# Adding the residual in a gated recurrent layer: by VectorE or by an accumulating transfer

### What does this kernel compute?

```python
xn = _layernorm(x)
# recurrent part: s_t = a*s_{t-1} + (1-a)*xn_t, then a dense layer, plus a 5-tap depthwise convolution
s = S @ W.T + b + conv5(xn) + conv_b
# gate: three cycles, each with a four-layer network tf = net(out)
out = xn
for _ in range(3):
    coupling = 0.1 + adaptive_range * (0.7 * gf + 0.3 * net(out) - 0.5) * 2.0
    out = out + coupling * twist(out)       # twist: a signed permutation of the four feature blocks
g = silu(out)
x = x + s * g                               # the line that the change is about
```

### What does the change do?

`finish` writes the product of `Gb` and `sret` straight into `xr`, and no longer adds. The load of `x` into `xr` by SyncE is gone. In its place GpSimd issues, once the product is there, a transfer of the same megabyte from HBM that adds onto what stands in `xr`; SyncE stores `xr` once that has landed. VectorE now waits for the store of two tiles before, since it writes the buffer itself.

```diff
@@ sync
-                if k < NT:
-                    if k < 2:
-                        sync.wait_ge(s_z, NT)
-                    else:
-                        sync.wait_ge(s_out[k % 2], 16 * (k // 2))
-                    sync.dma_start(out=xr[k % 2][:], in_=xt[k]).then_inc(s_xr[k % 2], 16)
-                if k >= 1:
-                    sync.wait_ge(s_fin, k)
+                if k >= 1:
+                    sync.wait_ge(s_xr[(k - 1) % 2], 16 * ((k - 1) // 2 + 1))
                     sync.dma_start(out=yt[k - 1], in_=xr[(k - 1) % 2][:]).then_inc(s_out[(k - 1) % 2], 16)
@@ gpsimd
+            def add_residual(k):
+
+                pool.wait_ge(s_fin, k + 1)
+                pool.dma_start(out=xr[k % 2][:], in_=xt[k], accum_op=ALU.add).then_inc(s_xr[k % 2], 16)
+
             for k in range(1, NT):
                 halo(k)
+                add_residual(k - 1)
+            add_residual(NT - 1)
@@ vector, finish(k)
-                dve.tensor_mul(out=Gb[:], in0=Gb[:], in1=sv_[k % 2][:]).then_inc(s_f2, 1)
-                dve.wait_ge(s_f2, k + 1)
-                dve.wait_ge(s_xr[k % 2], 16 * (k // 2 + 1))
-                dve.tensor_add(out=xr[k % 2][:], in0=Gb[:], in1=xr[k % 2][:]).then_inc(s_fin, 1)
+                if k >= 2:
+                    dve.wait_ge(s_out[k % 2], 16 * (k // 2))
+                dve.tensor_mul(out=xr[k % 2][:], in0=Gb[:], in1=sv_[k % 2][:]).then_inc(s_fin, 1)
```

More of the change, by code:

```diff
@@ L233, in build_nc @@
         s_tg = sem("s_tg")
-        s_f2 = sem("s_f2")
         s_fin = sem("s_fin")
```

### Where does the old version spend its time?

How to read it: one execution, slowest core, us unless ns; L and a number is a source line. 1 busy time by engine, 2 the same in 40 slices (tenths; PEclk the granted TensorE clock), 3 DMA queues, 4 the chain that set the end, 5 groups by cost and what they waited for, 6 DMA issues and landing times.

```text
span 864.9 us, 16564 instructions; the slowest of 8 cores (853.7 to 864.9 us)
## 1 busy us (share of the span) xinstructions
PE 719.6 (83%) x5916; PEld 571.8 (66%) x5916; DVE 655.4 (76%) x932; ACT 543.0 (63%) x1078; POOL 62.0 (7%) x113
## 2 busy tenths in 40 slices
PE   0123579958999999999999999999999999999940
PEld 0000153425888888888888888888888888888820
DVE  3214646424689898989899898989898999898766
ACT  1000053114687878787969797877878787879551
POOL 6000110200001010101010010101010101010000
PEclk9975799977999999999999999999999999999965
DMA  8991374220031313131213223131313131220211
GB/s 197 257 201 64 114 238 167 78 110 1 2 111 49 111 49 112 50 110 50 111 49 111 75 86 107 59 139 64 111 49 111 50 111 50 111 99 2 99 49 49
DMA packets 20222, 81.35 MB, mean 94 GB/s; under 512 B 2736, under 2 KB 5808, under 8 KB 14000
## 3 DMA queue, kind: packets, MB, share of 16 engines
q1 hardware_dynamic: 14944, 75.55, 24.8%
q0 software_dynamic: 5200, 4.75, 3.8%
HBM read 68.20 MB, written 16.81 MB: 98 GB/s over the span
## 4 chain that ended last, share of the span: by engine, by line
PE 72%; DMA 10%; ACT 6%; DVE 6%; issue 4%; SPq 1%; ACTq 0%; POOL 0%; DVEq 0%; POOLq 0%
PE pb L802 20%; PE pb L832 13%; PE pb L778 10%; PE pb L790 10%; PE pb L835 8%; PE pb L812 5%; PE pb L767 4%; DMA Gb<-x_n 4%; DMA scr_stats<-mrT 3%; DMA xn<-x_n 2%; DMA xr<-x_n 2%; DVE bnst L547 1%; PE pb L820 1%; ACT h L409 1%; ACT h L422 1%
## 5 line engine op out<-in xcount | busy, mean ns | idle before, releaser
L802 PE MATMUL pb<-h,w2b 128*128 128x256 bf16 x1536 | 182.6, 278 | 18.1 <-ACT h L409 16.5
L802 PEld LDWEIGHTS pb<-h,w2b 128*128 128x128 bf16 x1536 | 151.0, 99 | 45.1 <-issue 25.4
L409 ACT ACTIVATE h<-pre,svec_s 128x256 bf16<-128x256 f32 x256 | 116.0, 521 | 48.0 <-DVE pre L633 45.9
L832 PE MATMUL pb<-svb,wtsb 128*128 128x256 bf16 x1024 | 132.7, 272 | 1.9 <-issue 1.4
L778 PE MATMUL pb<-xnb,w1b 128*128 128x256 bf16 x1024 | 124.7, 274 | 0.0
L832 PEld LDWEIGHTS pb<-svb,wtsb 128*128 128x128 bf16 x1024 | 98.9, 98 | 17.6 <-issue 6.2
L778 PEld LDWEIGHTS pb<-xnb,w1b 128*128 128x128 bf16 x1024 | 99.7, 97 | 15.3 <-issue 0.9
L416 ACT ACTIVATE h<-pb,svec_s 128x256 bf16<-128x256 f32 x192 | 78.6, 471 | 38.4 <-PE pb L802 36.5
L835 PE MATMUL pb<-xnb,diag 128*128 128x256 bf16 x640 | 91.0, 272 | 0.0
L790 PE MATMUL pb<-xnb,w1b 128*128 128x256 bf16 x512 | 87.3, 272 | 0.0
L585 DVE TENSOR_TENSOR_SCAN scanb<-a_s,carry,xn 128x256 f32<-128x256 f32 x128 | 83.8, 725 | 0.0
(11 more groups left out here) (101 smaller groups left out, 992.9 us busy)
## 6 DMA issues: line engine op xcount, KB each, us to landing
xn<-x_t SPq DMA_DIRECT2D x16, 1024.0 KB, 4.8
xr<-x_t SPq DMA_DIRECT2D x16, 1024.0 KB, 8.2
y_t<-xr SPq DMA_DIRECT2D x16, 1024.0 KB, 3.9
xr<-x_n SPq DMA_DIRECT2D x7, 1024.0 KB, 8.2
sret<-w_ret_t SPq DMA_DIRECT2D x4, 1024.0 KB, 26.8
MR<-scr_stats SPq DMA_DIRECT2D x16, 256.0 KB, 6.1
Zb<-x_n SPq DMA_DIRECT2D x3, 1024.0 KB, 9.9
Gb<-x_n SPq DMA_DIRECT2D x3, 1024.0 KB, 11.3
```

The lines of the kernel that those rows point to most:

```text
L409: act.activation(out=h1[0][:, 2 * j + m, :], in_=pre[:, n % 4, m, :], func=AF.Gelu, bias=svec[:, SV_B1 + 2 * j + m:SV_B1 + 2 * j + m + 1]) ...
L802: i = pe.matmul(out=bank[:, m * TT:(m + 1) * TT], lhsT=w2b[:, cc, e * P:(e + 1) * P], rhs=h1[c == 0][:, cc, :], start=(cc == 0), stop=(cc ...
L832: pe.matmul(out=o, lhsT=wtsb[:, c, e * P:(e + 1) * P], rhs=svb[:, c, :], start=(c == 0), stop=False)
```

### How long did it take before?

| what | before |
|---|---|
| device time, median of 3 runs | 863.8 us |
| device time of the profiled execution | 866.39 us |
| span of its slowest core, first to last instruction | 864.9 us |
| spans of the 8 cores | 853.7 to 864.9 us |
| TensorE (PE) busy | 719.6 us, 83% of the span |
| VectorE (DVE) busy | 655.4 us, 76% |
| ScalarE (ACT) busy | 543.0 us, 63% |
| GpSimd (POOL) busy | 62.0 us, 7% |
| mean rate of all transfers | 94 GB/s |
| chain that ended last, by engine | PE 72%, DMA 10%, ACT 6%, DVE 6%, issue 4% |

### What was predicted before the run?

TensorE was taken to bound the steady loop (busy 40.22 of 41.00 us), so nothing is gained there; the end sums 858.1 + 0.9 + 8 + 4.3 = 871.3 against 864.9 us. Predicted 871 us, range 866 to 885.

### Faster or slower?

Run time went up by 0.78%.

| | before | after |
|---|---|---|
| device time, median | 864.2 us | 873.17 us |
| ratio to before | | 1.0078, 95% interval 1.0054 to 1.0102 |
| profiled execution, device time | 866.39 us | 873.88 us |
| span of its slowest core | 864.9 us | 872.3 us |
| VectorE busy | 655.4 us | 619.1 us |

The two medians of the table are 9.0 us apart, the profiled executions 7.5 us, and the ratio stands for 6.7 us. The kernel before took 866.8 us in the median when the experiments ran, 2.6 us above the table's, so a median of four executions is good to 2 or 3 us, and the last 2 us of the 9.0 are not accounted for.

A forecast was written before the change was run, and what follows sets the result against it.

The forecast's parts named there:

- the loop gains nothing from a freer VectorE: Steady loop: removing the 2.29 us add per tile leaves VectorE idle for two microseconds, TensorE no faster; nothing gained.
- The sum at the end: After the last multiplication: 858.1 + 0.9 + 8 + 4.3 = 871.3 against 864.9 us, +6 us, with signals +7.
- the 0.9 us of issuing: At the end: GpSimd takes 0.92 us to issue the transfer, as for an earlier 1 MB transfer, before the 8 us.
- The term of 8 us: At the end: the accumulating 1 MB transfer takes 8 us, estimated between one and two plain loads of 4.8 us.
- The strongest way to slower: Loop: issuing takes 2.5 us or first halo copy stays 2.13; TensorE stalls; about 892 us. Slower overall: 0.20.
- its margin: Loop: halo copies behind the transfer in GpSimd's queue are ready near 641.6 us, 0.6 us before attention needs them.
- The prediction's price for losing this race: Loop: late halo copies stall TensorE about 1.5 us in each of 14 tiles, 21 us more.
- One reading of the prediction: Loop: beside an idle VectorE, GpSimd makes both halo copies at 0.19 us each, the first no longer 2.13 us.

### Why was the prediction right, and where its terms were off?

**The main cause.** The kernel became 0.8% slower (medians 873.17 and 864.2 us, ratio 1.0078) because the last tile's residual can only be fetched and added once the last product is written, and nothing is left to overlap it. From the start of the last product to the end, the path grew from 9.0 to 15.3 us (mean of eight cores; 9.08 to 15.96 us on the slowest), while the loop of 16 tiles ahead of it stayed at 623 us. With the last tile alone given back to VectorE and all fifteen others left to accumulating transfers, the end was 9.0 us again and the kernel took 865.7 us, a ratio to before of 0.9979. That is shown by a run.

**That the loop gains nothing from a freer VectorE was right.** The prediction held that the add ended just as the next coupling value arrived, so that its removal would only leave VectorE idle. VectorE's waits for that value of ScalarE's grew from 57.2 to 95.8 us in total, 38.6 us more, where 36.3 us of its work had gone, and the loop took 623.5 us against 623.2. With the residual left out altogether, neither added nor fetched, the loop took 623.3 us: there was no hidden gain that the transfer ate.

**The sum at the end was right as a whole, in part by luck.** The prediction added 0.9 us of issuing, 8 us of moving and the store to the end of the last product, and got +6.4, called +7; the end grew by 6.9 us on the slowest cores and by 6.3 in the mean. The time to landing counts from the start of the issue (landing at 8.7 us, the store's start at 8.75 us, both from there), so the 0.9 us of issuing was counted twice. Against that, the signal from VectorE to GpSimd took 0.54 us, for which the prediction had only its rounding from 6.4 up to 7, and the transfer took 8.75 us on the slowest core and 8.25 us in the mean from issue to the start of the store, not 8. So 0.54 + 8.75 = 9.3 us, or 8.8 in the mean, stands where 0.9 + 8 = 8.9 was forecast. The store took 4.4 us, not 4.3. The medians lie 9.0 us apart, 2 us more than the end grew by. That is left open: medians of the kernel before, taken at two times, were themselves 2.6 us apart (864.2 and 866.8 us).

**The term of 8 us was a guess between one and two plain loads, and it can now be split.** The same transfer without the addition landed in 5.2 us and moved at about 414 GB/s; with it, 8.8 us at about 200 GB/s, both on the slowest cores. In the mean of eight cores the last tile's transfer took 5.41 and 8.25 us, 2.8 us for the addition. The Trainium skill, DMA: Bandwidth & Descriptors, section "Rules for kernel authors", says that an accumulating transfer reads its destination and writes it later. A halved rate agrees with that, though no run here shows the reads themselves. The same page, section "Anatomy of one DMA", fits a transfer issued by GpSimd by 2.0 us plus its bytes at 436 GB/s. An estimate by it is 2.0 + 1.05 MB / 436 GB/s = 4.4 us for a megabyte. The plain one took 5.2; for an accumulating one 4.4 would be half of the 8.8.

**The strongest way to slower did not occur, but its margin was misjudged.** GpSimd's halo copies, which TensorE's `attention` products wait for, now stand behind the transfer in its queue. The prediction had them ready 0.6 us ahead. In the tightest tile they were ready 0.14 us ahead, and TensorE had waited 0.30 us there, 0.14 us more than before; in most others it was 0.3 to 0.4 us. From the end of the product to the end of the copies the prediction's terms were 0.92 us of issuing and twice 0.19 of copying, 1.3 us; it took 1.74. The signal of 0.54 us was missing. The copies took 0.52 us each, where 0.19 was read from a copy without an issue ahead of it (0.21 and 0.20 us behind the plain transfer's shorter issue); why they are longer no run shows. The issuing was too large a term, since the first copy starts 0.55 us after the issue and the two copies overlap. The prediction's price for losing this race was 1.5 us a tile, 21 us. With the transfer issued in four parts, so that GpSimd was held for 3.52 instead of 0.86 us, the kernel took 945.0 us: 3.4 us of stall in each of 13 tiles, and behind each stall a granted clock that had fallen, to 0.50 for 4.8 us in the stretch looked at, which made TensorE busy for 27 us more in all. The fall of the clock was missing from that price. With the same parts issued behind the halo copies the kernel took 874.55 us, so it was the order in the queue and not the transfers.

**One reading of the prediction was right, with a reason that it only hinted at.** It took the first halo copy to shrink from 2.13 us "beside an idle VectorE", and it shrank, though to 0.52 and not to 0.19 us. Before, that copy began beside VectorE's product of two tiles in SBUF and ended with it, at 640.23 against 640.17 us, while the second took 0.19. The Trainium skill, SBUF — State Buffer, section "Who interferes with whom", says that a VectorE instruction with two inputs in SBUF contends with a GpSimd instruction that reads SBUF; the row agrees, and when the copies stood ahead of the transfer the first took 2.13 us again.

### What carries over to other kernels?

Moving an addition from a compute engine to a transfer gained nothing here, where that engine did not set the pace; ask first whether it does. Count apart what happens in the last tile, where the transfer stands in the open, and leave that tile with the engine. What is put into another engine's queue delays everything behind it: look for the consumers of what stands behind, and put the short, urgent work ahead of the long transfer. A stall of TensorE can cost more than its length: each of 3.4 us here cost 2.1 us more, because the granted clock had dropped in it.

### What did the runs show of the hardware?

An accumulating transfer of 1 MB float32 from HBM onto SBUF took 7.8 to 9.2 us from issue to landing in the loop and at the end (median 7.9 to 8.1 us on seven cores, 8.8 on the slowest) and moved about 200 GB/s; the same transfer without addition took 4.9 to 6.8 us (median 5.0 to 6.05 us by core) and moved about 414 GB/s. Its issue held GpSimd for 0.86 us against 0.53. Four issues of a quarter each held it for 3.52 us, 0.88 us each on average, no less than an issue of the whole. In a stall of 3.5 us the granted clock fell from 1.00 to 0.50 and stayed there for the 4.8 us behind it; eight products then took 1.87 us instead of 1.03.
